# Attention weights of the second output half stored to DRAM in the first sweep and loaded back in the second, with the prologue batched and the last batch done in one sweep

**Profile.** How to read it: one execution, slowest core, us unless ns; L and a number is a source line. 1 busy time by engine, 2 the same in 40 slices (tenths; PEclk the granted TensorE clock), 3 DMA queues, 4 the chain that set the end, 5 groups by cost and what they waited for, 6 DMA issues and landing times.

```text
span 4411.6 us, 44559 instructions
## 1 busy us (share of the span) xinstructions
PE 2662.0 (60%) x13568; PEld 2016.4 (46%) x13568; DVE 3669.9 (83%) x7819; ACT 2347.7 (53%) x2505; POOL 3166.6 (72%) x3205
## 2 busy tenths in 40 slices
PE   2343446656666566665666656665566666766668
PEld 1222335444444444444544545444445454544456
DVE  5566679978998789988899878997799888997786
ACT  3222346654665446654566545664466545664377
POOL 4777777777777777777777777777777777777700
PEclk9655557777776777777767777777776777677779
DMA  5555555566555655566565665556655665554522
GB/s 189 154 162 176 181 166 190 173 199 189 175 187 179 210 183 172 171 199 197 168 198 177 191 192 182 187 179 199 188 174 185 192 199 174 174 192 153 151 64 67
DMA packets 397909, 776.26 MB, mean 176 GB/s; under 512 B 64739, under 2 KB 245862, under 8 KB 381286
## 3 DMA queue, kind: packets, MB, share of 16 engines
q0 software_dynamic: 153600, 419.64, 31.3%
q1 hardware_dynamic: 244070, 353.77, 24.5%
HBM read 689.26 MB, written 83.89 MB: 175 GB/s over the span
## 4 chain that ended last, share of the span: by engine, by line
POOL 48%; issue 17%; DVE 14%; PE 5%; DMA 3%; ACT 1%; POOLq 0%; DVEq 0%; ACTq 0%
POOL gb L360 48%; DVE hl L641 4%; DMA gb<-h_table,idx 3%; DVE gb L641 3%; PE ps_l L916 2%; PE ps_av L888 2%; DVE val L705 1%; DVE lk L728 1%; DVE cand L613 1%; DVE top L610 1%; PE ps_t L911 1%; PE ps_l L917 1%; DVE top L622 1%; DVE wt L616 1%; ACT hcat L473 0%
## 5 line engine op out<-in xcount | busy, mean ns | idle before, releaser
L360 POOL DMA_INDIRECT gb<-h_table,idx x3200 | 3165.9, 989 | 1033.6 <-issue 963.7
L888 PE MATMUL ps_av<-hz,lk 128*128 128x256 f32 x3840 | 1183.2, 476 | 263.2 <-DVE hz L739 263.0
L888 PEld LDWEIGHTS ps_av<-hz,lk 128*128 128x128 f32 x3840 | 923.6, 247 | 516.5 <-issue 337.4
L641 DVE TENSOR_REDUCE hl<-gb 128x256 f32<-128x3328 f32 x128 | 742.1, 5798 | 343.3 <-DMA gb<-h_table,idx 343.3
L641 DVE TENSOR_REDUCE gb<-gb 128x256 f32<-128x3328 f32 x128 | 751.2, 5868 | 16.4 <-DMA gb<-h_table,idx 16.3
L911 PE MATMUL ps_t<-cf,hl 128*128 128x128 f32 x512 | 113.7, 363 | 693.5 <-DVE hl L641 693.5
L432 ACT ACTIVATE lk<-val,s2p 128x2048 f32<-128x2048 f32 (+1 forms) x240 | 379.4, 1581 | 237.2 <-PE ps_av L888 237.2
L916 PE MATMUL ps_l<-w,hcat 128*128 128x256 f32 x1024 | 442.6, 607 | 86.4 <-ACT hcat L473 86.4
L728 DVE SCALAR_TENSOR_TENSOR lk<-val,lk 128x512 f32<-128x512 f32 x720 | 455.1, 686 | 10.8 <-ACT lk L432 10.8
L376 ACT ACTIVATE sg<-ps_c 128x2048 bf16<-128x2048 bf16 x128 | 240.2, 1876 | 388.8 <-PE ps_c L868 349.9
L425 ACT ACTIVATE nbt<-edge 128x2048 bf16<-128x2048 uint8 (+1 forms) x240 | 356.3, 1485 | 134.0 <-DVE m_p L705 101.3
(11 more groups left out here) (96 smaller groups left out, 3865.7 us busy)
## 6 DMA issues: line engine op xcount, KB each, us to landing
ad<-in_adj SPq DMA_DIRECT2D x128, 1024.0 KB
edge<-edges_t SPq DMA_DIRECT2D x128, 512.0 KB
gb<-h_table,idx POOLq DMA_INDIRECT x3200
edges_t<-stage SPq DMA_DIRECT2D x32, 1024.0 KB, 6.3
xl<-in_x SPq DMA_DIRECT2D x128, 128.0 KB
hl<-h_table SPq DMA_DIRECT2D x128, 128.0 KB
x_rows<-x SPq DMA_DIRECT2D x128, 128.0 KB
xo<-x_rows SPq DMA_DIRECT2D x16, 1024.0 KB
```

Source lines behind the costliest of these rows:

```text
L360: pool.indirect_dma_start(gb[c][:, s + (c > 0), :], None, table[tb], bass.IndirectOffsetOnAxis(idx[u][:, k:k + 1], 0)).then_inc(gathered[c ...
L641: V.tensor_reduce(dst, gb[c][:, :, :].rearrange("p k c -> p c k"), AX.X, ALU.max).then_inc(maxed[c], 1)
L888: ins = T.matmul(ps_av[:, k * C:(k + 1) * C], lk_of(jj, u, drain)[:, k * P:(k + 1) * P], hz[jj][:, :], start=False, stop=False)
```

**Starting point.**

| | us |
|---|---|
| time, median of 3 | 4416.74 (4406.73 to 4417.03) |
| profiled execution, its own time | 4413.37 |
| its span in the profile | 4411.6 |
| PE busy | 2662.0 (60%) |
| DVE busy | 3669.9 (83%) |
| ACT busy | 2347.7 (53%) |
| POOL busy | 3166.6 (72%) |
| POOL, L360, gathers: busy, idle before them | 3165.9 in 3200 of 989 ns, 1033.6, of it 963.7 "issue" |
| DMA moved | 776.26 MB, 176 GB/s |

**Computes.**

```python
# x: (8, 2048, 256) fp32; adj: (8, 2048, 2048) int32, symmetric with ones on the diagonal
h = jnp.maximum(_layernorm(x), 0.0)
# layer 0: the first 25 neighbours of every node, gathered, their maximum over the neighbours
vals, idx = jax.lax.top_k(jnp.where(adj != 0, -jnp.arange(N), -inf), 25)
agg = gather(h, idx).max(axis=2)           # missing neighbours do not count; degree <= 25: max with 0
x = x + relu(concat([h, agg]) @ W0 + b0)
h = jnp.maximum(_layernorm(x), 0.0)
# layer 1: attention over the graph
h = h @ W1                                 # (8, 2048, 256)
e = leaky_relu((h @ a1)[:, :, None] + (h @ a2)[:, None, :], 0.4)
att = softmax(where(adj > 0, e, -1e20), axis=1)
x = x + gelu(att @ h)                      # (8, 2048, 2048) @ (8, 2048, 256)
```

**Change tried.** In the first sweep the exponentials of destinations 1024 to 2047 of each item (128 x 1024 fp32, 512 KB) are stored to a DRAM tensor, and in the second sweep they are loaded in place of the penalty, the scores, the leaky ReLU and the exponential; no edges are loaded for the second sweep. relu_part waits for the store of its buffer. The drain has one sweep of 8 steps: the banks that layer 0 no longer needs give the other eight accumulators (`whole`), and both output halves are written at the end. In the prologue the statistics, the roots and the normalisation of the first batch's 16 row tiles are done in batches instead of in 8 alternations between VectorE and ScalarE, and the first index search comes after them. The diff is cut: the arguments `sweep` that fall away, declarations, and the semaphore counts rewritten with firsts and seconds are left out in part.

```diff
@@ -259,10 +279,26 @@
             store_edges(0, 0)
-            def step(b, tb, t, n, a, l, e, w, last):
+            def store_p(i, jj):
+                sp.wait_ge(S["exp_ready"], firsts(i) + 1)
+                sp.wait_ge(p_in[jj], seconds(i) // 2 * 16)
+                sp.dma_start(p_rest[i % 32], lk[jj][:, HALF:N]).then_inc(p_stored[jj], 16)
+            def load_p(i, jj):
+                sp.wait_ge(p_stored[jj], (seconds(i) // 2 + 1) * 16)
+                sp.wait_ge(S["av_done"], i)
+                sp.dma_start(lk[jj][:, 0:HALF], p_rest[i % 32 - 16]).then_inc(p_in[jj], 16)
+            def step(b, tb, t, n, a, l, e, w, last, new, old):
                 v = b * TILES + t
                 u = t % 2
+                it = (b - 1) * 32 + t * 2
+                sweep, before = t // 8 % 2, (t - 1) // 8 % 2
+                if old and before:
+                    load_p(it - 1, 1)
                 if n:
                     m = (b + 1) * PAIRS + t - N_FIRST
...
@@ -289,12 +325,18 @@
                         load_l(1 - tb, b + 1, 0, 0)
                     else:
                         load_l(tb, b, t + 1, (t + 1) % 2)
+                if old and not before and l:
+                    store_p(it - 2, 0)
+                if new and sweep:
+                    load_p(it, 0)
                 if a:
                     sp.wait_ge(S["signed"], v + 5)
                     load_adj(v + 6, u)
                 if l:
                     sp.wait_ge(S["stats_ready"], PAIRS + v + 1)
                     sp.dma_start(x1_dram[bass.ds(v * P, P), :], x1[u][:, :]).then_inc(x1_stored[u], 16)
+                if old and not before and l:
+                    store_p(it - 1, 1)
                 if n:
                     if t == N_FIRST:
...
@@ -397,6 +447,20 @@
                                                bias=nmr[u][:, k:k + 1], scale=rs[u][:, k:k + 1])
                 ins.then_inc(S["hn_ready"], 1)
+            def first_norms():
+                act.wait_ge(S["stats_ready"], PAIRS)
+                nc.scalar.activation(ln_first[:, :], mv_first[:, :, 1], ACT.Ln, bias=EPS).then_inc(S["ln_ready"], PAIRS)
+                act.wait_ge(S["ln_ready"], PAIRS)
+                nc.scalar.activation(rs0_first[:, :], ln_first[:, :], ACT.Exp, scale=-0.5).then_inc(S["rs0_ready"], PAIRS)
+                act.wait_ge(S["norm_ready"], PAIRS)
+                for m in range(PAIRS):
+                    for k in range(2):
+                        row = first_rows(m)[:, k, :]
+                        ins = nc.scalar.activation(row, row, ACT.Relu, bias=nmr_first[:, 2 * m + k:2 * m + k + 1],
+                                                   scale=rs_first[:, 2 * m + k:2 * m + k + 1])
+                    ins.then_inc(S["hn_ready"], 1)
             def load_tables():
                 act.add_instruction(mybir.InstLoadActFuncSet(
...
@@ -410,36 +474,29 @@
             load_tables()
             first_masks(0)
-            for m in range(PAIRS):
-                u = m % 2
-                act.wait_ge(first_in[m], 16)
-                root(m, u, slice(0, 2))
-                norm_pair(m, u, first_rows(m))
+            first_norms()
             for a in range(1, 4):
                 first_masks(a)
-            def blocked(i, k, jj, u, cols, drain):
+            def blocked(i, k, jj, u, drain):
                 act.wait_ge(edge_in[u], k * 16 + 16)
-                act.wait_ge(S["val_ready"], i - drain)
-                nc.scalar.activation(blocked_of(jj, drain)[:, cols], edge[u][:, jj, cols], ACT.Identity, scale=BLOCKED, bias=-BLOCKED
+                act.wait_ge(S["val_ready"], firsts(i) - drain)
+                nc.scalar.activation(blocked_of(jj, drain)[:, :], edge[u][:, jj, :], ACT.Identity, scale=BLOCKED, bias=-BLOCKED
                                      ).then_inc(S["blocked_ready"], 1)
-            def relu_part(i, j, jj, sweep, u, drain):
-                w = HALF if sweep else N
-                act.wait_ge(S["val_ready"], i + 1)
+            def relu_part(i, j, jj, u, drain):
+                act.wait_ge(S["val_ready"], firsts(i) + 1)
                 act.wait_ge(S["av_done"], i - 2 if drain else i)
-                nc.scalar.activation(lk_of(jj, u, drain)[:, 0:w], val[jj][:, 0:w], ACT.Relu, scale=1 - SLOPE,
+                act.wait_ge(p_stored[jj], min(firsts(i) // 2, (NB - 1) * PAIRS) * 16)
+                nc.scalar.activation(lk_of(jj, u, drain)[:, :], val[jj][:, :], ACT.Relu, scale=1 - SLOPE,
                                      bias=s2p[:, bass.ds(j, 1)]).then_inc(S["relu_ready"], 1)
-            def exp_part(i, j, jj, sweep, u, drain):
-                act.wait_ge(S["leaky_ready"], i + 1)
+            def exp_part(i, j, jj, u, drain):
+                act.wait_ge(S["leaky_ready"], firsts(i) + 1)
                 bias, q = nb[:, bass.ds(j, 1)], lk_of(jj, u, drain)
-                if sweep == 0:
-                    nc.scalar.activation(q[:, :], q[:, :], ACT.Exp, bias=bias, accum_out=za[:, bass.ds(j, 1)]
-                                         ).then_inc(S["exp_ready"], 1)
-                else:
-                    nc.scalar.activation(q[:, 0:HALF], q[:, 0:HALF], ACT.Exp, bias=bias).then_inc(S["exp_ready"], 1)
+                nc.scalar.activation(q[:, :], q[:, :], ACT.Exp, bias=bias, accum_out=za[:, bass.ds(j, 1)]
+                                     ).then_inc(S["exp_ready"], 1)
             def flush(f):
...
@@ -448,6 +505,14 @@
                 nc.scalar.activation(go[:, :, :], ps_av[:, :].rearrange("p (k c) -> p k c", c=C), ACT.Gelu
                                      ).then_inc(S["gelu_done"], 1)
                 load_tables()
+            def flush_last():
+                act.wait_ge(S["sweep_done"], 2 * NB)
+                for k0, k1, accumulators in ((0, 4, ps_c), (4, 6, ps_t), (6, 8, ps_l)):
+                    ins = nc.scalar.activation(go_last[:, k0:k1, :], accumulators[:, :].rearrange("p (k c) -> p k c", c=C),
+                                               ACT.Gelu)
+                ins.then_inc(S["gelu_done"], 1)
             def step(b, i, u, t, n, a, l, new, old, fl, drain):
...
@@ -459,22 +524,22 @@
                 j = i * 4 + u * 2 - 16 * sweep
                 j1 = j - 1 if t % 8 else 15
                 j2 = j - 2 if t % 8 else 14
-                cols = slice(HALF, N) if sweep else slice(0, N)
-                if new:
-                    blocked(it, k - PAIRS, 0, u, cols, drain and t > 0)
-                if old and not drain:
-                    exp_part(it - 2, j2, 0, before, 1 - u, drain)
-                if old:
-                    relu_part(it - 1, j1, 1, before, 1 - u, drain and t > 0)
-                if old and drain:
-                    exp_part(it - 2, j2, 0, before, 1 - u, drain)
+                start, rest = new and not sweep, old and not before
+                if start:
+                    blocked(it, (b - 1) * 4 + i, 0, u, drain and t > 0)
+                if rest and not drain:
+                    exp_part(it - 2, j2, 0, 1 - u, drain)
+                if rest:
+                    relu_part(it - 1, j1, 1, 1 - u, drain and t > 0)
+                if rest and drain:
+                    exp_part(it - 2, j2, 0, 1 - u, drain)
                 if l:
                     act.wait_ge(S["cat_transposed"], v + 1)
                     nc.scalar.copy(hcat[:, :, :], ps_t[:, :].rearrange("p (k n) -> p k n", n=P)).then_inc(S["cat_ready"], 1)
                 if fl is not None:
                     flush(fl)
-                if new:
-                    blocked(it + 1, k - PAIRS, 1, u, cols, drain)
+                if start:
+                    blocked(it + 1, (b - 1) * 4 + i, 1, u, drain)
                 if a:
                     sign(k + 2, v + 4, u)
                 if l:
...
@@ -545,15 +611,32 @@
                 dve.wait_ge(order, o.n)
                 dve.sem_clear(order)
-            def statistics(o, src, slot, u, ready=None):
-                n = o.mark(V.bn_stats(bn6[:, slot, :], src))
-                dve.wait_ge(order, n)
-                ins = V.bn_aggr(mv[u][:, slot, :], bn6[:, slot, :])
-                if ready is not None:
-                    ins.then_inc(ready, 1)
-                else:
-                    o.mark(ins)
+            def first_statistics(o):
+                for m in range(PAIRS):
+                    dve.wait_ge(first_in[m], 16)
+                    for k in range(2):
+                        n = o.mark(V.bn_stats(bn6_first[:, 2 * m + k, :], first_rows(m)[:, k, :]))
+                dve.wait_ge(order, n)
+                for m in range(TILES):
+                    ins = V.bn_aggr(mv_first[:, m, :], bn6_first[:, m, :])
+                ins.then_inc(S["stats_ready"], PAIRS)
+            def first_normaliser(o):
+                mean, var = mv_first[:, :, 0], mv_first[:, :, 1]
+                dve.wait_ge(S["rs0_ready"], PAIRS)
+                n = o.mark(V.tensor_tensor(lt_first[:, 0, :], rs0_first[:, :], rs0_first[:, :], ALU.mult))
```

(167 more changed lines are left out.)

12 lines of the change are left out of this document (8 added, 4 removed).

**Estimate beforehand.** The prediction took GpSimd's pace to bound the kernel from first gather to last (3165.9 us of gathers, 963.7 us of issue). 4417 less 50 (gathers), 21 (prologue) and 40 (drain) gave 4306 us, range 4255 to 4370.

**Outcome.** Change in run time: -2.8%.

The changed kernel takes 4288.89 us (median of 4, 4284.81 to 4296.11); the kernel before, timed beside it, 4411.9 us (4406.73 to 4417.03). The ratio is 0.9724, with a 95% interval of 0.971 to 0.9738: 123 us faster.

The account below looks back on a forecast made before the run.

Parts of the forecast that it names:

- the work removed would be mostly off the path: Second sweeps: VectorE, ScalarE and TensorE time removed is mostly off the path, since GpSimd waits only 16.2 us for VectorE's maxima.
- The gathers, forecast at 50 us: Second sweeps: 1400 gathers with 0.049 us excess each, 69 us, lose VectorE's val additions and leaky ReLU; 50 us gained.
- the quarter held back: Second-sweep gathers: of 69 us of excess only 50 us was taken as gain, because hz and other work stay.
- the long gathers: Second sweeps: long gathers lie where VectorE starts on val or the leaky ReLU; 1.63 us beside a val addition.
- The prologue, forecast at 21 us: Before the first gather: eight ping-pongs become one batch, rows and indices ready at about 32 us, not 53.14; 21 us gained.
- The drain, forecast at 40 us: After the last gathers: 155.5 us of 32 half items becomes one sweep of 16 whole items, about 113 us; 40 us gained.
- two-part flush: End of the drain: flushing the output in two parts costs 2 us more, counted within the drain's 40 us gain.
- the added traffic: Stores and loads, 59 MB each way, delay VectorE and GpSimd: 1.2 us per step, 134 us, at worst 4490 us; slower 0.03.

**Why the prediction was right, and where one of its terms was short.**

Forecast were 4306 us, in a range of 4255 to 4370; measured 4288.89 us.

**The main cause of the 123 us.** GpSimd's issue of gathers sets the pace from the first gather to the last, and half of the gain comes from there: in the second sweeps VectorE no longer runs additions and multiply-adds with two operands in SBUF, and the gathers of these sweeps went from 0.9965 to 0.9517 us each, 61.6 us in all, where the stretch from the first gather to the last became 61.3 us shorter. A gather that starts while such an instruction runs takes longer by about the rest of that instruction. With instructions of the same shapes put back on VectorE, their results unused, the kernel took 4343.4 us instead of 4288.9, and the gathers' total was 3162.1 us instead of 3107.0, nearly back at the 3165.9 of the kernel before. With as many reductions of one operand, which kept VectorE busy as long, it took 4288.0 us. The other half lies at the ends: 22.0 us before the first gather and 39.4 us after the last.

**That the work removed would be mostly off the path: right.** VectorE lost 323 us and ScalarE 400 us. With 324 us of ScalarE's work put back as instructions whose results nobody uses, the kernel took 4292.4 us, inside the spread of the changed kernel's runs (4284.8 to 4296.1). Waits of GpSimd for VectorE's maxima were 16.2 us before and after.

**The gathers, forecast at 50 us: right in kind, short in size.** They gave 61.6 us. The prediction read 0.049 us of excess per gather from two windows (0.986 less 0.937) and kept a quarter of it back for the hz multiplication and other work that stays; no row of the trace gave it that quarter. The gather-by-gather means show what was wrong in that: the excess was 0.050 us (0.9965 less 0.9462 in round 0), and only 0.0055 us of it is left in the second sweeps, where the hz multiplication, the search and the maxima go on. The term that failed is the quarter held back; nearly all of the excess belonged to the two kinds of instruction that went. The two quotients were both some 0.01 too low, mostly as a window cuts the gathers at its ends, and their difference survived that. It also let the long gathers lie where VectorE starts on a val addition or a leaky ReLU. The traces put it the other way round: a gather during which VectorE starts on one is not lengthened, a gather that starts while one runs is.

The mechanism as the traces show it: before, 440 of the 2775 gathers of both sweeps took over 1.0 us, and only 3 of the 425 in round 0; after, 204 in the first sweeps and 41 in the second. In the second sweeps of the kernel before, 241 gathers started while VectorE ran a val addition (110 of them) or a leaky multiply-add (131). Against an undisturbed 0.946 us they are 61.7 us longer in all, 30.3 and 31.4 us: as much as the second sweeps gained. In the run with two-operand work put back, 222 gathers started while it ran and are 54.9 us longer in all, and 94 overlapped it but had started first: none of these took over 0.957 us. The later a gather started in the instruction, the less it was lengthened: with 0.54 us of the instruction left on average, by 0.41 us; with 0.41 left, by 0.28; with 0.34 left, by 0.21; with less than 0.13 left, hardly at all. A few were held through the following instruction as well and took up to 1.80 us. The place of the operands counts too. In the kernel before, VectorE also runs two kinds of instruction with one operand in PSUM and one in SBUF, and none of the 82 gathers that started while one of them ran was lengthened by more than 0.01 us.

The Trainium skill, "SBUF — State Buffer", section "SBUF: two separate sides", states that VectorE and GpSimd share one pair of SBUF ports under an exclusive lock, which a VectorE instruction with two SBUF inputs takes against a GpSimd instruction that reads SBUF, and that the one that comes second fully blocks. For the gather as the one that comes second this case agrees: it stands for about the rest of the instruction that was there first, less some 0.13 us, and the instructions that cost 55.1 us with two SBUF operands cost nothing as reductions of one. That VectorE in its turn is held by a gather that was there first, no run here shows: the two-operand instructions put back took 0.681 us whether they started during a gather or not.

**The prologue, forecast at 21 us: right.** The first gather starts 22.0 us earlier. With the old prologue put back into the changed kernel the time rose by 24.4 us and the profiled span by 21.9, so an earlier first gather reaches the end whole, as nothing downstream has slack. The forecast of the start at about 32 us (31.1 measured) was an estimate for which it gave no working; that it came within 1 us is in part luck.

**The drain, forecast at 40 us: right, with small slips that nearly cancel.** From opening the accumulators to closing them TensorE took 155.5 us before and 117.5 after, where 113 was forecast (16 items at 6.91 us each are 110.6; the opening of eight banks, the slower first item and the closing matmuls make the rest). The two-part flush was to cost 2 us more and cost nothing: from the start of the last closing matmuls to the end it took 10.4 us before and 9.6 after, since the flush of the first eight accumulators runs beside the last eight products. The drain was not run alone; its 39.4 us come from the two traces: 38.0 and 0.8 from these two, 0.6 before the opening.

**The danger named in it, the added traffic: small.** The prediction feared that storing and loading 117 MB, which took the DMA share of a second sweep from 0.62 to 0.67 and the mean from 176 to 201 GB/s, would delay VectorE and with it GpSimd, at worst to 4490 us. A store landed in 3.4 us and a load in 3.9, little beside the 31 us of a step. With the bytes of these transfers cut to a thirty-second the kernel took 4284.4 us, 4.5 us less. In the first sweeps, where VectorE has the least to spare, a gather took 0.995 us before and 0.997 after.

**What stays open.** Additions and multiply-adds were put back only together, so the share of each (30.3 and 31.4 us) is from the trace alone. In the second sweeps the two-operand work brought back 54.4 of the 61.6 us. The other 7 us can come from where in a step the instructions fall, as only gathers that start in one are lengthened, or from the edge loads that went away, of which no run was made. The work put back on ScalarE and VectorE had no other engine waiting for it, so what waits between the engines cost was not run; GpSimd's waits for maxima, 16.2 us before and after, leave little room for it.

**What to carry to other kernels.**

When GpSimd's software-issued DMAs set the pace, work of another engine that never makes them wait can still be on the path: look at the duration of the DMA instructions themselves, stage by stage, against a stage without that work. Before valuing such work by its busy time, ask how many operands it reads from SBUF; here VectorE work of equal length cost 55 us with two SBUF operands and nothing as reductions of one, while a copy within SBUF lengthened the gathers that started in it. Then ask how many DMA instructions start while it runs, for only those were lengthened here. Trading such recomputation for a store and a load through DRAM paid here, where it raised the DMA share of a second sweep from 0.62 to 0.67 and a store and a load landed in 3.4 and 3.9 us of a step of 31.

**What the runs showed that was not expected.**

- Putting 262 us of one-operand VectorE work back (3346.5 to 3609.0 us busy, 84% of the span) cost nothing: 4288.0 against 4288.9 us. GpSimd's waits for maxima were 16.7 us there, against 16.2.
- An instruction with two SBUF operands disturbs only a gather that starts while it runs: 54.9 us over 222 such gathers, nothing over the 94 that overlapped it but started first. In the changed kernel the first sweeps still carry 1400 x 0.050 = 70 us of such lengthening, nearly all of it beside the instructions that stayed there.
- One operand alone does not clear an instruction. At the start of each round with attention VectorE copies 128x2048 fp32 within SBUF in 1.2 us, and in the kernel before each of the 7 gathers that started during a copy took 1.38 to 2.00 us.
- In the drain TensorE took whole items one every 6.91 us from the second to the last, without a gap: one sweep turned a stretch at the pace of VectorE and ScalarE (16 half products in 88 us before) into one at TensorE's.
